# A decoder layer's TensorE order: state groups ahead of scores, the second half's projections at new slots, and filler matmuls moved

## What was changed

Only order, slots, banks and fillers change; all real matmuls stay.

- The first pair's row maximum goes from slot 9 to 8 (so its scores from 7 to 6), and the values of units 0 and 1 both to slot 13.
- Queries of the second half go from slot 14 to 11, and into bank 6 (that of the attention values) rather than bank 0, so they are out of `TURNS`; the first values wait for their copy. Keys go from 18 to 17, values from 22 to 29. ScalarE's copies follow: queries slot 12, keys 18, values 31.
- On TensorE the order inside a slot becomes: state, attention output, **sum**, **scores**, **context transpose**, probabilities, values, then hidden, queries, keys, values of the second half. Before: state, output, scores, sum, hidden, queries, keys, values of the half, probabilities, values, context transpose.
- On ScalarE the second half's copies come behind the softmax work of a slot (from slot 4 on), and the context's copy ahead of it. The sign of slot 12 is left to the tail.
- Fillers: a state's two go behind the transposes, and up to slot 19 they go away, with those ahead of values. Those ahead of the probabilities' transposes become 0, 2, 0, 2 for the first four units (before 4, 4, 2, 2) and 2, 4, 0, 2 for the units of later windows (before 2 each). The two ahead of a window's first scores go behind them.
- The last state's transpose uses bank 6 and waits for the last context copy instead of the gather before it.

```diff
@@ -79,3 +79,3 @@
 DA_BANKS = 3
-FIRST_PAIR = [9, 20, 32, 44]
+FIRST_PAIR = [8, 20, 32, 44]
 SECOND_PAIR = [14, 26, 38, 50]
@@ -93,5 +93,7 @@
 HF = S // 2
-HIDDEN_SLOTS, QUERY_SLOT, KEY_SLOT, VALUE_SLOT = (8, 9), 14, 18, 22
-QUERY_OUT, KEY_OUT, VALUE_OUT, HIDDEN_OUT = (1, 15), (2, 19), (3, 22), 10
+HIDDEN_SLOTS, QUERY_SLOT, KEY_SLOT, VALUE_SLOT = (8, 9), 11, 17, 29
+QUERY_OUT, KEY_OUT, VALUE_OUT, HIDDEN_OUT = (1, 12), (2, 18), (3, 31), 10
+FIRST_VALUES = 13
 WARM_ROWS, WARM_GAP = 2, 3
+LAST_HALF = 19
 
@@ -104,3 +106,3 @@
 def value_slot(a):
-    return max_slot(a) + 3
+    return max(max_slot(a) + 3, FIRST_VALUES)
 
@@ -141,5 +143,5 @@
     for s in range(SLOTS):
-        uses += [("state", n) for n in range(DS) if state_slot(n) == s]
+        uses += [("state", n) for n in range(DS - 1) if state_slot(n) == s]
         uses += [("out", w) for w in range(TT) if out_slot(w) == s]
-        uses += [(kind, 1) for kind, at in (("q", QUERY_SLOT), ("k", KEY_SLOT), ("v", VALUE_SLOT)) if at == s]
+        uses += [(kind, 1) for kind, at in (("k", KEY_SLOT), ("v", VALUE_SLOT)) if at == s]
     return uses
@@ -263,3 +265,3 @@
         bank_row = bank_turn
-        bank_q = (bank[5], bank_turn)
+        bank_q = (bank[5], bank[6])
         bank_k = (bank[4], bank_turn)
@@ -268,2 +270,3 @@
         bank_val = bank[6]
+        bank_last = bank_val
         bank_z = bank[4:6]
@@ -601,2 +604,13 @@
 
+            def projected(s):
+
+                if s in QUERY_OUT:
+                    queries(QUERY_OUT.index(s))
+                if s in KEY_OUT:
+                    keys(KEY_OUT.index(s))
+                if s in VALUE_OUT:
+                    half_values(VALUE_OUT.index(s))
+                if s == HIDDEN_OUT:
+                    hidden(1)
+
             signs = 0
@@ -634,10 +648,7 @@
                 decay(s + DA_BANKS)
-                if s in QUERY_OUT:
-                    queries(QUERY_OUT.index(s))
-                if s in KEY_OUT:
-                    keys(KEY_OUT.index(s))
-                if s in VALUE_OUT:
-                    half_values(VALUE_OUT.index(s))
-                if s == HIDDEN_OUT:
-                    hidden(1)
+                if s < EC:
+                    projected(s)
+                for w in range(TT):
+                    if window_slot(w) + 4 == s:
+                        context_out(w)
                 for a in range(UNITS):
@@ -647,8 +658,8 @@
                         probs_out(a)
+                if s >= EC:
+                    projected(s)
                 for w in range(TT):
-                    if window_slot(w) + 4 == s:
-                        context_out(w)
                     if residual_slot(w) + 3 == s:
                         norm1(w)
-                if FIRST_SIGN <= s and (s - FIRST_SIGN) % SIGN_EVERY == 0:
+                if FIRST_SIGN <= s and (s - FIRST_SIGN) % SIGN_EVERY == 0 and s != QUERY_OUT[1]:
                     next_signs(1)
@@ -731,3 +742,3 @@
                     dve.wait_ge(gath_done, n)
-                nc.vector.scalar_tensor_tensor(acc[:, 1], bank_turn[:], c_cols[:, n:n + 1], acc[:, 1], ALU.mult, ALU.add)                    .then_inc(gath_done, 1)
+                nc.vector.scalar_tensor_tensor(acc[:, 1], (bank_turn if n < DS - 1 else bank_last)[:], c_cols[:, n:n + 1], acc[:, 1], ALU.mult, ALU.add)                    .then_inc(gath_done, 1)
 
@@ -978,3 +989,3 @@
             def queries(f):
-                half_free(f, "q")
+                pe.wait_ge(hid_done, f + 1)
                 if f == 0:
@@ -1018,4 +1029,2 @@
                     pe.wait_ge(pT_done, a)
-                if g == 0 and w:
-                    stay_warm(bank_unit[0], WARM_TURN)
                 for b in range(2):
@@ -1030,5 +1039,7 @@
                             last.then_inc(score_mm, 1)
+                if g == 0 and w:
+                    add_zeros(WARM_TURN)
 
             def probs_T(a):
-                add_zeros(WARM_PROBS if a >= 2 else WARM_PAIR)
+                add_zeros(warm_probs(a))
                 pe.wait_ge(exp_done, a + 1)
@@ -1042,6 +1053,7 @@
                 if a == 0:
-                    pe.wait_ge(hid_done, 2)
+                    pe.wait_ge(q_done, 2)
                 if g == 0 and w:
                     pe.wait_ge(cT_done, w)
-                add_zeros(WARM_VALUES)
+                if max_slot(a) > LAST_HALF:
+                    add_zeros(WARM_VALUES)
                 pe.wait_ge(pT_done, a + 1)
@@ -1069,4 +1081,2 @@
                     pe.wait_ge(r1_done, TURNS[k - 1][1] + 1)
-                elif before == "q":
-                    pe.wait_ge(q_done, 2)
                 elif before == "k":
@@ -1089,9 +1099,12 @@
             def state_T(n):
-                turn_free(("state", n))
                 if n < DS - 1:
-                    stay_warm(bank_turn, WARM_STATE)
+                    turn_free(("state", n))
+                else:
+                    pe.wait_ge(cT_done, TT)
                 pe.wait_ge(h_done, EC * (n + 1))
                 for c in range(EC):
-                    last = tr(bank_turn[:, c * P:(c + 1) * P], h[:, n % 2, c, own_tile(1)], ident[:])
+                    last = tr((bank_turn if n < DS - 1 else bank_last)[:, c * P:(c + 1) * P], h[:, n % 2, c, own_tile(1)], ident[:])
                 last.then_inc(state_Td, 1)
+                if n < DS - 2:
+                    add_zeros(WARM_STATE if state_slot(n) > LAST_HALF else 0)
 
@@ -1154,2 +1167,8 @@
                         last.then_inc(down_mm, 1)
+
+            def warm_probs(a):
+
+                if max_slot(a) <= LAST_HALF:
+                    return (0, WARM_PROBS, 0, WARM_PROBS)[a]
+                return (WARM_PROBS, WARM_PAIR, 0, WARM_PROBS)[a % GROUPS]
 
@@ -1207,2 +1226,5 @@
                         attention_out(w)
+                for m in range(DS):
+                    if sum_slot(m) == s:
+                        add_state(m)
                 for a in range(UNITS):
@@ -1210,5 +1232,10 @@
                         scores(a)
-                for m in range(DS):
-                    if sum_slot(m) == s:
-                        add_state(m)
+                for w in range(TT):
+                    if window_slot(w) + 4 == s:
+                        context_T(w)
+                for a in range(UNITS):
+                    if max_slot(a) + 1 == s:
+                        probs_T(a)
+                    if value_slot(a) == s:
+                        values(a)
                 if s in HIDDEN_SLOTS:
@@ -1222,10 +1249,2 @@
                     half_values(1)
-                for a in range(UNITS):
-                    if max_slot(a) + 1 == s:
-                        probs_T(a)
-                    if value_slot(a) == s:
-                        values(a)
-                for w in range(TT):
-                    if window_slot(w) + 4 == s:
-                        context_T(w)
                 if s in LAST_SLOTS:
```

## The computation

```python
c = x @ Wc + bc                                  # 512 -> 256, per token
q, k, v = c @ Wq + bq, c @ Wk + bk, c @ Wv + bv  # 16 heads, windows of 128 tokens
probs = softmax(q @ k.T / 4 + rel_bias[rel])
x = layernorm(x + (probs @ v) @ Wd + bd)

u = silu(conv(in_proj @ ctx)); delta = softplus(dt_proj @ dt_lo + b)
for t in tokens:                                 # 16 states for each of 512 channels
    state = state * exp(delta[t] * A) + delta[t] * u[t] * B[t]
    y[t] = state @ C[t]
x = layernorm(x + (y + D * u) * silu(x))

xq = round(rms_norm(x) * 127 / max|.|)
x = layernorm(x + ((silu(xq @ sign(Wg).T) * (xq @ sign(Wu).T)) @ sign(Wd).T))
```

## Where the time went without the edit

| what | value |
|---|---|
| time, median of 3 runs | 198.48 us (197.68 to 224.77) |
| the profiled execution | 199.14 us |
| its span on the slowest core (core 7) | 197.3 us |
| spans of the eight cores | 192.6 to 197.3 us |
| busy on core 7: PE, DVE, ACT, POOL | 180.2, 146.5, 131.9, 100.5 us |
| slots 0 to 67 on core 7, about | 30 to 153 us |

### Profiler output for the unedited kernel

One profiled execution on the slowest core, in us unless ns is written; L12 is line 12 of the kernel. 1 busy time (PEld: TensorE's weight loads), 2 busy tenths in 40 slices (PEclk: granted clock), 3 DMA queues, 4 the chain that ended last, 5 costly groups with the idle time before them and its releaser, 6 DMA issues.

```text
span 197.3 us, 3217 instructions; the slowest of 8 cores (192.6 to 197.3 us)
## 1 busy us (share of the span) xinstructions
PE 180.2 (91%) x1169; PEld 139.6 (71%) x1169; DVE 146.5 (74%) x207; ACT 131.9 (67%) x265; POOL 100.5 (51%) x76
## 2 busy tenths in 40 slices
PE   7999998998999989999699987999998999999960
PEld 7633557887888776888568875689867978676620
DVE  0079069999766575996989969599998996656563
ACT  2264787978839599487975979459695955933300
POOL 3004005999992918598587894949954130000011
PEclk9999999999969999999999999699999999999997
DMA  4999148996220352037036136630574000000002
GB/s 148 259 288 338 65 59 250 357 343 191 70 66 0 51 231 64 3 42 279 30 40 244 66 43 236 143 141 0 208 256 178 0 0 3 0 0 5 2 0 106
DMA packets 6050, 23.70 MB, mean 120 GB/s; under 512 B 833, under 2 KB 1361, under 8 KB 4242
## 3 DMA queue, kind: packets, MB, share of 16 engines
q1 hardware_dynamic: 5538, 22.25, 36.7%
q10 hardware_dynamic: 496, 1.25, 2.4%
HBM read 22.93 MB, written 0.57 MB: 119 GB/s over the span
## 4 chain that ended last, share of the span: by engine, by line
PE 43%; DVE 20%; ACT 15%; issue 11%; POOL 5%; DMA 4%; POOLq 0%; SPq 0%; DVEq 0%; ACTq 0%
PE bank L1138 7%; PE bank L1150 7%; DVE h L721 6%; ACT probs L541 5%; PE bank L1086 5%; POOL b_x L393 4%; DVE h L689 4%; DMA cols<-cols_dram 4%; ACT bank L533 3%; PE bank L1050 3%; PE bank L1036 3%; PE bank L1159 2%; PE bank L1083 2%; PE bank L1027 2%; PE bank L1023 2%
## 5 line engine op out<-in xcount | busy, mean ns | idle before, releaser
L721 DVE TENSOR_TENSOR_SCAN h<-bank,b_x 128x512 f32<-128x512 f32 x64 | 74.5, 1205 | 6.7 <-PE bank L1102 3.5
L393 POOL TENSOR_TENSOR b_x<-u,bc_row 128x1024 f32<-128x1024 f32 x30 | 70.2, 2363 | 14.1 <-DMA bc_row<-bc_scratch 14.1
L533 ACT ACTIVATE bank<-ctx_delta,a_neg 128x512 f32<-128x512 f32 x64 | 43.6, 696 | 17.6 <-DVE h L721 17.6
L427 POOL TENSOR_TENSOR h<-h,bc_row 128x512 f32<-128x512 f32 x16 | 20.3, 1272 | 23.3 <-DVE h L721 23.3
L1164 PE MATMUL bank<-ones 128*128 128x128 f32 x188 | 28.8, 301 | 2.3 <-POOL zeros L381 1.3
L1164 PEld LDWEIGHTS bank<-ones 128*128 128x128 f32 x188 | 25.5, 211 | 3.6 <-POOL zeros L381 1.3
L1159 PE MATMUL bank<-ones,zeros 128*128 128x128 f32 x158 | 24.6, 278 | 0.0
L1159 PEld LDWEIGHTS bank<-ones,zeros 128*128 128x128 f32 x158 | 21.5, 192 | 3.8 <-issue 3.5
L541 ACT ACTIVATE probs<-bank,neg_max 128x128 f32<-128x128 f32 x64 | 18.4, 378 | 0.4 <-DVE neg_max L738 0.4
L420 POOL TENSOR_TENSOR rs<-ve,neg_half 128x1 f32<-128x1 f32 x2 | 1.3, 674 | 33.0 <-DVE ve L875 33.0
L732 DVE SCALAR_TENSOR_TENSOR acc<-bank,c_cols,acc 128x512 f32<-128x512 f32 x16 | 11.8, 740 | 5.8 <-PE bank L1095 5.8
(11 more groups left out here) (133 smaller groups left out, 291.7 us busy)
## 6 DMA issues: line engine op xcount, KB each, us to landing
w_raw<-w_dram SPq DMA_DIRECT2D x6, 1024.0 KB, 7.2
bc_row<-bc_scratch SPq DMA_DIRECT2D x15, 320.0 KB, 5.0
d_a<-w_dram SPq DMA_DIRECT2D x4, 1024.0 KB, 12.0
xT_k<-xT_dram SPq DMA_DIRECT2D x1, 1024.0 KB, 12.9
x<-x_dram SPq DMA_DIRECT2D x1, 1024.0 KB, 15.7
xT_k<-w_dram SPq DMA_DIRECT2D x1, 1024.0 KB, 8.1
ctx_delta<-w_dram SPq DMA_DIRECT2D x1, 1024.0 KB, 4.8
wqkv<-wqkv_dram SPq DMA_DIRECT2D x1, 768.0 KB, 14.6
```

The source lines that it names most:

```text
L393: nc.gpsimd.tensor_tensor(b_x[:, n % 2, halves(i)], u[:, halves(i)], b_row[:, n % BROWS].unsqueeze(1).to_broadcast([P, EH, S]), ALU.mult)\
L427: nc.gpsimd.tensor_tensor(h[:, n % 2, :, own_tile(0)], h[:, n % 2, :, own_tile(0)], c_row[:, n % BROWS].unsqueeze(1).to_broadcast([P, EC, ...
L533: nc.scalar.activation(bank_da[k % DA_BANKS][:], delta[:, c], ACT.Exp, scale=a_neg[:, c, n:n + 1])\
L721: nc.vector.tensor_tensor_scan(h[:, n % 2, c], bank_da[k % DA_BANKS][:], b_x[:, n % 2, c], 0.0, ALU.mult, ALU.add)\
```

## Expected

VectorE's scans set the pace, with 14.2 us of waits put down to TensorE's order; the steps' lead summed to 6.9 us, taking 197.3 of span to 190.4, plus 1.84 and scaled to the median: 191.6 us, range 188 to 198.

## Timing with the edit

New time over old: 0.9526, so faster.

The changed kernel took 189.45 us (median of 4, 189.19 to 190.4). The kernel before, beside it, took 198.77 (median of 4, 197.68 to 224.77). A program on all eight cores has some executions in which a whole die is slowed, as in that 224.77; ratios leave them out, and for experiments 5 to 8, where they were the most, the text goes by undisturbed cores. The ratio is 0.9526, with an interval of 0.9481 to 0.9572. The forecast was 191.6. The profiled execution took 189.55 us, with 187.7 of span on its slowest core, now core 3.

A forecast was written before the change was run, and what follows sets the result against it.

The follow-up runs named there:

- experiments 5 to 8: Changed kernel with queries at slot 12; plus first values at 14; plus keys at 13; separately, second half's values at 22: ratios 0.9566, 0.955, 0.9566, 0.9579.
- kernel 5: Changed kernel with the second half's queries at slot 12 and their copy at 13; ratio 0.9566 against the kernel before.
- kernel 10: Changed kernel with queries at slot 12, first values at 14, and no two fillers ahead of each attention output; 190.03 us, ratio 0.9518.

## Review

### What to carry to other kernels

Where one engine sets the pace and another feeds it strictly in order, walk the feeder's list item by item with start-to-start prices from its own rows, and write down the new wait of each place and not only the one that goes. A reorder's parts don't add up: the same two-line swap was worth 2.5 us alone and 5.25 with the moves around it, so measure it inside the version that will stay. Judge filler by the slowest core over several executions, since taking it out speeds up the median core and spreads the cores apart.

### What was not expected of the hardware

A stay at the lower clock has no fixed price: 0.65 to 0.9 us of the stretch at slots 15 and 16, about 1.7 each at the two places of before, and 4.1 where it went on through the keys (kernel 5). And less filler shows in the spread first: kernel 10 has 2.6 us between its slowest and its median core where the changed kernel has 1.0, and only with all slot filler gone does every core fall, to 0.926 and below.
